# Two mixture-of-experts stages of a fused kernel: choosing tokens and running the experts in one block, token numbers made expert by expert, gates fetched with the rows

## The chip, the cores and the metric

The kernel runs on one core of a Trainium2 chip. The metric is the device time of the whole program in microseconds.

## The reference

The program is a chain of stages over 4,096 tokens of 128 numbers (8 sequences of 512): a small mixture of experts (moe0), a window attention, moe1, the stage ffn0, a long attention block with a dense network, and ffn1, which has the form of ffn0. The change touches ffn0 and ffn1 only. In the reference's layer each token gets scores for 8 experts, and each expert takes its 1,024 best tokens (capacity 2.0), which is what the kernel computes as follows:

```
xn     = layernorm(x)                          # 4096 x 128
score  = softmax(xn @ Wr)                      # 4096 x 8
for e in 8 experts:
    ids  = the 1024 tokens with the highest score[:, e]
    y    = gelu(xn[ids] @ W1[e] + b1[e]) @ W2[e] + b2[e]      # 128 -> 512 -> 128
    x[ids] += 0.5 * score[ids, e] * y
```

## The kernel before

Everything is float32 except small tables in bfloat16. A `Stage` is a block of code for all engines; at its end its semaphores are cleared and all engines meet at a barrier. Inside a stage each engine has its own instruction stream, and only semaphores order one engine against another. `Chain` is a helper with which an engine waits for the end of each of its own instructions before it issues the next.

A layer (`ffn` in `build`) is three stages. `norm_stage` normalises x, stores the rows in the DRAM tensor `xn_rows` and x itself in `acc_rows`, and makes the logits. `choose_tokens` (tiles named ffn0c_, ffn1c_) finds, for each expert, the score that exactly 1,024 tokens reach, by a search of 15 steps that settles two bits each. In a step VectorE counts, for three candidates, the scores that reach them (L689), TensorE sums the counts (L629), and VectorE keeps the digit (L693 to L695) and forms the next candidates (L686). After the search the tokens above and equal to the threshold are masked, their positions in the expert's list are counted by matrix products and scans on VectorE (`ranks`, L720 to L726), and a position is split into `hi` (0 to 7) and `lo` (0 to 127). One-hot tables of both (`fields`, `hot_lo`) are then multiplied on TensorE, 256 products of 128x128 by 40 columns (L650), which put token number and gate of each position in its place: `slot_id` and `slot_gate` of all 8 experts at once. The gate travels as three bfloat16 parts, whose tables GpSimd makes (L601).

`expert_mlps` (tiles ffn0m_, ffn1m_) then runs the experts. For each one GpSimd gathers 8 x 128 rows of `xn_rows` with indirect DMAs (L848), TensorE turns them (L916), multiplies by W1 (L925) and, after ScalarE's Gelu (L963), by W2 (L935); VectorE multiplies by the gate (L986), and GpSimd adds the rows into `acc_rows` with 8 indirect DMAs (L868), which I call scatters. An expert is two units of 512 tokens. The scatters of an expert are issued only when those of the expert before it have landed, as two experts may add to one row. GpSimd's queue is written by hand: the gathers of experts 0 to 2, and then by turns the scatters of expert e and the gathers of expert e + 3. With them it copies token numbers, gates and biases of each expert into small tiles (L843, L858), as the body of the hardware loop has fixed addresses.

## Time and profile before

| what | us |
|---|---|
| median of 3 runs | 1984.59 (1983.73 to 1992.0) |
| the profiled execution's own time | 2001.15 |
| its span, first to last instruction | 1999.5 |
| granted clock of TensorE, mean over the span | 0.832 of 2.4 GHz |

The span is what the profile's rows add up to. The profiled execution took 16.56 us more than the median, so a time for the median is worked out as a difference, made in the profile and taken from the median.

### The profile page before, as it was taken

The numbers are of one execution on the slowest core, as the hardware profiler recorded it, in microseconds if no ns is written. First come the engines' busy times: TensorE is split into PE (matmuls) and PEld (weight loads), VectorE is DVE, ScalarE is ACT, GpSimd is POOL, SyncE is SP. The second block draws the span as 40 slices with busy tenths as digits, with TensorE's granted clock in tenths as the row PEclk, the third lists the DMA queues.
The fourth block names the chain that finished last, engine by engine and source line by source line (L and its number), as shares of the span: only waits on it lengthen the run. The fifth ranks groups of instructions, "written<-read, shape, count | busy, mean of one in ns | idle before, by whom it ended". The sixth has DMA issues, their size and how long they took to land. (4 is left out here: it accounts for less than half of the span.)

```text
span 1999.5 us, 45280 instructions
## 1 busy us (share of the span) xinstructions
PE 1391.1 (70%) x14672; PEld 796.1 (40%) x14672; DVE 1012.5 (51%) x2593; ACT 808.4 (40%) x1401; POOL 764.5 (38%) x1215
## 2 busy tenths in 40 slices
PE   2865699996893039776175899884999783059773
PEld 1333234342341025454033566543664451036442
DVE  5466577774546771110654577475882326841110
ACT  1445377775451043111163677662552421142220
POOL 3441355554260047787011122101440100337885
PEclk9988699999896559888576999877998896569887
DMA  4006322220002013333263222052540011013333
GB/s 127 11 5 223 100 71 65 65 64 13 11 0 85 0 32 65 62 61 32 57 211 117 78 90 93 15 190 97 161 139 0 11 36 49 0 45 62 60 62 67
DMA packets 147373, 136.64 MB, mean 68 GB/s; under 512 B 17191, under 2 KB 134572, under 8 KB 147246
## 3 DMA queue, kind: packets, MB, share of 16 engines
q1 hardware_dynamic: 124750, 118.67, 18.8%
q0 software_dynamic: 22528, 16.79, 6.3%
q8 instruction: 49, 0.80, 0.2%
q14 instruction: 46, 0.38, 0.1%
HBM read 75.89 MB, written 60.82 MB: 68 GB/s over the span
## 5 line engine op out<-in xcount | busy, mean ns | idle before, releaser
L1640 DVE TENSOR_REDUCE attw_minus_max<-attw_banks 128x2 f32<-128x640 f32 (+1 forms) x192 | 178.5, 955 | 66.6 <-PE attw_banks L1415 61.9
L1617 ACT ACTIVATE attw_weights<-attw_banks 128x768 f32<-128x768 f32 (+1 forms) x192 | 165.0, 880 | 60.2 <-PE attw_banks L1449 57.6
L1640 DVE TENSOR_REDUCE two_minus_max<-two_banks 128x4 f32<-128x768 f32 x128 | 119.1, 953 | 77.5 <-PE two_banks L1415 77.4
L1378 POOL TENSOR_SCALAR_AFFINE_SELECT attw_weights<-attw_weights 128x512 f32<-128x512 f32 x192 | 117.6, 637 | 96.9 <-ACT attw_weights L1617 96.2
L1617 ACT ACTIVATE two_weights<-two_banks 128x768 f32<-128x768 f32 (+1 forms) x128 | 114.4, 918 | 42.7 <-PE two_banks L1415 42.2
L868 POOL DMA_INDIRECT acc_rows<-ffn1m_y,ffn1m_ids_added x64 | 100.4, 1569 | 22.0 <-issue 19.1
L868 POOL DMA_INDIRECT acc_rows<-ffn0m_y,ffn0m_ids_added x64 | 100.1, 1564 | 22.1 <-issue 19.4
L1430 PE MATMUL attw_banks<-attw_k_rows,attw_q_rows 64*64 64x320 bf16 (+1 forms) x1024 | 71.3, 313 | 39.1 <-DMA attw_k_rows<-k_stack 27.8
L963 ACT ACTIVATE ffn1m_hidden<-ffn1m_banks,ffn1m_b 128x512 f32<-128x512 f32 x64 | 41.7, 689 | 132.1 <-POOL ffn1m_b L858 106.0
L963 ACT ACTIVATE ffn0m_hidden<-ffn0m_banks,ffn0m_b 128x512 f32<-128x512 f32 x64 | 41.5, 689 | 132.2 <-POOL ffn0m_b L858 106.1
L925 PE MATMUL ffn1m_banks<-ffn1m_xgT,ffn1m_w 128*128 128x512 f32 x128 | 72.1, 715 | 32.2 <-ACT ffn1m_hidden L963 30.5
L925 PE MATMUL ffn0m_banks<-ffn0m_xgT,ffn0m_w 128*128 128x512 f32 x128 | 71.9, 714 | 32.3 <-ACT ffn0m_hidden L963 30.6
L1489 PE MATMUL attw_banks<-attw_weights,attw_values 128*32 128x384 f32 (+1 forms) x1024 | 89.7, 445 | 3.2 <-POOL attw_weights L1378 3.1
L1449 PE MATMUL attw_banks<-attw_q_rows,attw_k_rows 64*128 64x384 bf16 (+1 forms) x512 | 68.8, 306 | 7.9 <-DVE attw_minus_max L1640 6.9
L935 PE MATMUL ffn0m_banks<-ffn0m_w,ffn0m_hidden 128*128 128x128 f32 x512 | 72.6, 285 | 0.0
L935 PE MATMUL ffn1m_banks<-ffn1m_w,ffn1m_hidden 128*128 128x128 f32 x512 | 72.6, 285 | 0.0
L848 POOL DMA_INDIRECT ffn0m_xg<-xn_rows,ffn0m_ids_gathered x64 | 62.0, 969 | 23.3 <-issue 16.3
L848 POOL DMA_INDIRECT ffn1m_xg<-xn_rows,ffn1m_ids_gathered x64 | 61.9, 967 | 23.2 <-issue 15.7
L461 PE MATMUL moe1e_banks<-moe1e_we,moe1e_xT_tile 128*128 128x512 f32 x128 | 67.1, 607 | 0.0
L1923 ACT ACTIVATE two_weights<-two_banks 128x512 f32<-128x512 f32 x64 | 38.2, 597 | 71.1 <-PE two_banks L1849 71.1
L461 PE MATMUL moe0e_banks<-moe0e_we,moe0e_xT_tile 128*128 128x512 f32 x128 | 66.7, 602 | 0.0
L1489 PE MATMUL two_banks<-two_weights,two_values 128*32 128x256 f32 (+1 forms) x1024 | 64.6, 364 | 2.1 <-issue 2.1
(532 smaller groups left out, 3305.8 us busy)
## 6 DMA issues: line engine op xcount, KB each, us to landing
attw_q_rows<-q_stack SPq DMA_DIRECT2D x32, 256.0 KB, 2.8
attw_k_rows<-k_stack SPq DMA_DIRECT2D x32, 256.0 KB, 3.0
two_q_rows<-q_stack SPq DMA_DIRECT2D x32, 256.0 KB, 2.8
two_k_rows<-k_stack SPq DMA_DIRECT2D x32, 256.0 KB, 3.0
two_q_rows<-q_stack SPq DMA_DIRECT2D x64, 128.0 KB, 2.7
two_k_rows<-k_stack SPq DMA_DIRECT2D x64, 128.0 KB, 2.8
q_stack<-two_parts SPq DMA_DIRECT2D x16, 384.0 KB, 2.8
k_stack<-two_parts SPq DMA_DIRECT2D x16, 384.0 KB, 3.1
```

The lines of the kernel that those rows point to most:

```text
L461: mm = pe.matmul(bank, xT[:, k, :], we[:, 512 * h:512 * h + 512], start=False, stop=True)
L848: pool.indirect_dma_start(xg[:, u, k, :], None, xn_rows, bass.IndirectOffsetOnAxis(ap=ids_in[:, u, k:k + 1], axis=0)).then_inc(s_g[u][half ...
L868: pool.indirect_dma_start(acc_rows, bass.IndirectOffsetOnAxis(ap=ids_out[:, u, k:k + 1], axis=0), y[:, u, k, :], None, compute_op=ALU.add) ...
L925: pe.matmul(ps[:, 4 + c, :], w1[:, u, c * P:(c + 1) * P], xgT[:, m % 2, :], start=True, stop=True).then_inc(s_h, 1)
L935: pe.matmul(o, h[:, m % 2, c, k * P:(k + 1) * P], w2[:, u, c, :], start=(k == 0 and c == 0), stop=False, skip_group_check=True)
L963: act.activation(h[:, m % 2, c, :], ps[:, 4 + c, :], ACT.Gelu, bias=b1[:, u, c:c + 1])\
L1378: ins = pool.affine_select(out=o, in_=o, compare_op=ALU.is_ge, fill=0.0, base=0, pattern=[[0, 4], [over_q, P]], channel_multiplier=over_k)
L1430: pe.matmul(ps[64 * h:64 * h + 64, 2 * pair + hh, at:at + k1 - k0], qs[rows, g, prl, (2 * i + h) * H:(2 * i + h + 1) * H], ks[rows, g, prl ...
L1449: mm = pe.matmul(ps[part, 2 * pair + hh, at:at + q1 - q0], ks[rows, g, prl, keys], qs[rows, g, prl, q0:q1], start=(h not in begun), stop=F ...
L1489: mm = pe.matmul(p_oT[32 * hl:32 * hl + 32, q0:q1], vs[:, g, k, hl, :], pt[:, (g * U + 2 * call + prl) % NB, hh, at:at + q1 - q0], start=( ...
L1617: act.activation(pt[:, (g * U + n) % NB, :, 0:w], ps[:, 2 * pair:2 * pair + 2, 0:w], ACT.Exp, scale=SCALE).then_inc(s_exp, 1)
L1640: dve.tensor_reduce(nmax[:, g % 2, :, 4 * prl:4 * prl + 4][:, :, tiles], ps[:, 2 * pair:2 * pair + 2, 0:count * w].rearrange("p a (i w) -> ...
```

## The change

`choose_tokens` and `expert_mlps` become one function and one stage, `token_experts`. Inside it:

- `xn_rows` has 136 numbers in a row instead of 128: the 8 gates of the token stand behind its normalised values. SyncE stores them with one DMA of 4,096 pieces of 32 bytes, and VectorE reads the gate from the gathered row. GpSimd waits for that store before its first gather.
- The search loses an instruction a step: the kept digit and the next candidates come from one operation (L792), from a table of digits with four columns instead of three. The hardware loop is written out.
- The positions come from products alone. The 32 tile totals of each expert are turned into columns by a product with one column of ones, ScalarE spreads them, and products with the new constant tables `earlier_bf` and `same_bf` add what stands in earlier tiles and what the tokens above the threshold take up. The scans are gone. Tokens past place 1,024 get a `hi` that no table has.
- Position is now `hi` (0 to 15) times 64 plus `lo` (0 to 63). Tables and products are made for one expert at a time: 64 products of 128x64 by 16 columns each, 512 in all, with token number and no gate.
- The token numbers of expert e are ready (`s_ids`) before those of e + 1. GpSimd may gather after each; TensorE begins to turn rows only when all eight are done, as the banks are shared.
- GpSimd makes no copies between its DMAs, as everything is written out without a loop and the tiles are read in place.

The core of the diff (the rest of `token_experts` keeps the form of what it replaces):

```diff
-                pool.iota(C["digit_1_2_3"][:, :], pattern=[[1, 3]], base=1, channel_multiplier=0,
+                pool.iota(C["digit_0_to_3"][:, :], pattern=[[1, 4]], base=0, channel_multiplier=0,
...
+                step(pool.affine_select(out=C["earlier_bf"][:, :], in_=C["same_bf"][:, :], compare_op=ALU.is_ge,
+                                        fill=0.0, base=-1, pattern=[[1, P]], channel_multiplier=-1))
...
-def choose_tokens(nc, C, name, logits, cap, slot_id, slot_gate):
+def token_experts(nc, C, name, logits, x, xn_rows, sums, W1, b1col, W2, bias_at, out=None):
...
+            @block.sync
+            def _(sp):
...
+                for e in range(2):
+                    weights(e)
+                sp.wait_ge(s_gate, 1)
+                sp.dma_start(xn_rows[:, D:ROW].rearrange("(t p) e -> p t e", p=P), gate[:, :, :]).then_inc(s_gates, 16)
+                for e in range(E - 2):
+                    sp.wait_ge(s_y, 2 * e + 2)
+                    weights(e + 2)
...
+                def gather(e):
+                    pool.wait_ge(s_ids, e + 1)
+                    for k in range(HI):
+                        pool.indirect_dma_start(
+                            xg[:, e % G, k, :], None, xn_rows,
+                            bass.IndirectOffsetOnAxis(ap=ids[:, e, k:k + 1], axis=0)).then_inc(s_g[e % G][k // 4], 16)
+
+                def scatter(e):
+                    if e:
+                        pool.wait_ge(s_sc[e - 1], HI * 16)
+                    for k in range(HI):
+                        if k % 4 == 0:
+                            pool.wait_ge(s_yev, 2 * e + k // 4 + 1)
+                        pool.indirect_dma_start(
+                            sums, bass.IndirectOffsetOnAxis(ap=ids[:, e, k:k + 1], axis=0),
+                            y[:, e % 2, k, :], None, compute_op=ALU.add).then_inc(s_sc[e], 16)
+
+                pool.wait_ge(s_gates, 16)
+                for e in range(G):
+                    gather(e)
+                for e in range(E):
+                    scatter(e)
+                    if e + G < E:
+                        gather(e + G)
...
+                for e in range(E):
+                    if e >= 2:
+                        act.wait_ge(s_hot, e - 1)
+                    act.activation(lo_wide[:, e % 2, :, :], spread(lo_bf[:, e, :], LO, 2), ACT.Copy).then_inc(s_wide, 1)
...
+                for e in range(E):
+                    pe.wait_ge(s_fields, e // 2 + 1)
+                    pe.wait_ge(s_hot, e + 1)
+                    if e >= 2:
+                        pe.wait_ge(s_ids, e - 1)
+                    for t in range(nt):
+                        for v in range(2):
+                            mm = pe.matmul(p_got[e % 2][LO * v:LO * v + LO, :, :], hot_lo[:, e % 2, t, :],
+                                           fields[:, e // 2 % 2, :, v:16:2, (e % 2) * nt + t],
+                                           start=(t == 0), stop=False, skip_group_check=True)
+                    mm.then_inc(s_pick, 1)
...
+                pe.wait_ge(s_ids, E)
+                transposes(0)
...
+                    step(dve.scalar_tensor_tensor(cand[:, (n + 1) % 2, :], C["digit_i"][:, n + 1, :], tried[:, 0:1],
+                                                  add[:, :].broadcast_to([P, 4]), ALU.bitwise_or, ALU.bitwise_or))
...
+                    step(dve.scalar_tensor_tensor(place[:, n, :, :].rearrange(flat), p_pos[n],
+                                                  LO - 1.0, mask[:, n, :, :].rearrange(flat), ALU.add, ALU.mult))
...
+                for e in range(E):
+                    if e % 2 == 0:
+                        columns(e // 2)
+                    dve.wait_ge(s_wide, e + 1)
+                    if e >= 2:
+                        dve.wait_ge(s_pick, e - 1)
+                    dve.tensor_tensor(hot_lo[:, e % 2, :, :], spread(lo_no[:, :], nt, 1), lo_wide[:, e % 2, :, :],
+                                      ALU.is_equal).then_inc(s_hot, 1)
+                    if e:
+                        expert_ids(e - 1)
+                expert_ids(E - 1)
...
-        xn_rows = nc.dram_tensor("xn_rows", [nt * P, D], F32, kind="Internal").ap()
+        xn_rows = nc.dram_tensor("xn_rows", [nt * P, D + 8], F32, kind="Internal").ap()
```

Three places of the instruction order show it. The first is GpSimd's queue from the first gather of ffn0 on. Before, the copies into `ids_gathered`, `ids_added`, `gate` and `b` stand between the DMAs, and the loop's body repeats from the second branch on:

```order
L843 COPY ffn0m_ids_gathered<-ffn0S_slot_id 128x8
L848 DMA ffn0m_xg<-xn_rows,ffn0m_ids_gathered 128x128 x8
L858 COPY ffn0m_ids_added<-ffn0S_slot_id 128x8
L858 COPY ffn0m_gate<-ffn0S_slot_gate 128x8
L858 COPY ffn0m_b<-ffn0S_b1col 128x4
...
L868 DMA acc_rows<-ffn0m_y,ffn0m_ids_added 4096x128 x8
...
L843 COPY ffn0m_ids_gathered<-ffn0S_slot_id 128x8
L845 REGISTER_ALU
L848 DMA ffn0m_xg<-xn_rows,ffn0m_ids_gathered 128x128 x4
L875 ISA
L858 ISA
L858 COPY ffn0m_ids_added<-ffn0S_slot_id 128x8
```

Now the same queue, from its tables of numbers to the first scatters (L639) and the gathers behind them. Between DMAs nothing stands, and the first 24 gathers are in one piece:

```order
L614 IOTA ffn0m_token_in_tile 128x1
L616 IOTA ffn0m_lo_number 128x64
L617 IOTA ffn0m_tile_number 128x64
L618 IOTA ffn0m_hi_number 128x1024
L622 COPY ffn0m_score<-ffn0m_score_groups 128x8x16 x2
L623 TENSOR_SCALAR ffn0m_gate<-ffn0m_score 128x256
L629 DMA ffn0m_xg<-xn_rows,ffn0m_ids 128x136 x24
L639 DMA acc_rows<-ffn0m_y,ffn0m_ids 4096x128 x8
L629 DMA ffn0m_xg<-xn_rows,ffn0m_ids 128x136 x8
```

The second place is one step of the search on VectorE. Before, with the loop's register work (the ISA rows are waits and semaphore steps):

```order
L686 TENSOR_TENSOR ffn0c_candidates<-ffn0c_found,all_digit_int 128x3
L30 ISA
L689 TENSOR_SCALAR ffn0c_hit,ffn0c_counts<-ffn0c_score_T,ffn0c_candidates 128x256 x3
L691 REGISTER_ALU
L693 REGISTER_ALU
L693 SCALAR_TENSOR_TENSOR ffn0c_digits_kept<-ffn0c_banks,all_digit 128x3
L30 REGISTER_ALU
L694 TENSOR_REDUCE ffn0c_digit_kept<-ffn0c_digits_kept 128x1
L30 REGISTER_ALU
L695 TENSOR_TENSOR ffn0c_found<-ffn0c_found,ffn0c_digit_kept 128x1
L30 REGISTER_ALU
L686 ISA
```

Now; three small operations stand between one set of counts and the next instead of four:

```order
L786 TENSOR_SCALAR ffn0m_hit,ffn0m_counts<-ffn0m_score_T,ffn0m_candidates 128x256 x3
L789 SCALAR_TENSOR_TENSOR ffn0m_digits_kept<-ffn0m_banks,all_digit 128x3
L791 TENSOR_REDUCE ffn0m_digit_kept<-ffn0m_digits_kept 128x1
L792 SCALAR_TENSOR_TENSOR ffn0m_candidates<-all_digit_int,ffn0m_candidates,ffn0m_digit_kept 128x4
L786 TENSOR_SCALAR ffn0m_hit,ffn0m_counts<-ffn0m_score_T,ffn0m_candidates 128x256 x3
```

The third place is VectorE from the table of `hi` to the token numbers. Before, the tables of all experts come first, then 32 tables `hot_lo` of 1,024 columns (four of them shown), and the numbers of all experts at the end:

```order
L745 TENSOR_TENSOR ffn0c_hot_hi<-ffn0c_hi,ffn0c_hi_number 128x2048
L748 TENSOR_SCALAR ffn0c_fields<-ffn0c_hot_hi,ffn0c_token_in_tile 128x2048
L759 TENSOR_TENSOR ffn0c_hot_lo<-ffn0c_lo_number,ffn0c_lo_wide 128x1024 x3
L759 TENSOR_TENSOR ffn0c_hot_lo<-ffn0c_lo_number,ffn0c_lo_bf 128x1024
...
L761 COPY ffn0c_got<-ffn0c_banks 128x320
L762 SCALAR_TENSOR_TENSOR ffn0S_slot_id<-ffn0c_got 128x64
L764 TENSOR_TENSOR ffn0c_got<-ffn0c_got 128x8x8
L765 TENSOR_TENSOR ffn0c_got<-ffn0c_got 128x8x8
L766 TENSOR_SCALAR ffn0S_slot_gate<-ffn0c_got 128x64
```

Now two tables `hot_lo` of 2,048 columns are made and the numbers of expert 0 are taken out; then the tables of the next two experts follow (L825 to L827):

```order
L825 TENSOR_TENSOR ffn0m_hot_hi<-ffn0m_hi_bf,ffn0m_hi_number 128x1024
L826 TENSOR_SCALAR ffn0m_fields<-ffn0m_hot_hi,ffn0m_token_in_tile 128x1024
L827 TENSOR_TENSOR ffn0m_fields<-ffn0m_hot_hi,ffn0m_tile_number 128x1024
L843 TENSOR_TENSOR ffn0m_hot_lo<-ffn0m_lo_number,ffn0m_lo_wide 128x2048 x2
L832 COPY ffn0m_picked<-ffn0m_banks 128x16
L833 SCALAR_TENSOR_TENSOR ffn0m_ids<-ffn0m_picked 128x8
L825 TENSOR_TENSOR ffn0m_hot_hi<-ffn0m_hi_bf,ffn0m_hi_number 128x1024
L826 TENSOR_SCALAR ffn0m_fields<-ffn0m_hot_hi,ffn0m_token_in_tile 128x1024
L827 TENSOR_TENSOR ffn0m_fields<-ffn0m_hot_hi,ffn0m_tile_number 128x1024
L843 TENSOR_TENSOR ffn0m_hot_lo<-ffn0m_lo_number,ffn0m_lo_wide 128x2048
L832 COPY ffn0m_picked<-ffn0m_banks 128x16
L833 SCALAR_TENSOR_TENSOR ffn0m_ids<-ffn0m_picked 128x8
```

## Rows read from the trace of the kernel before

**Rows 1.** The page's head.
```profile
span 1999.5 us, 45280 instructions
```

**Rows 2.** Busy time by stretch: length, each engine with its count, clock, DMA share, GB/s.
```profile
631.00:737.00 106.00, 19.32 (x280) 13.09 (x280) 87.72 (x238) 25.47 (x26) 20.05 (x13) 0.51 0.00 1
...
1669.00:1774.00 105.00, 19.32 (x280) 13.10 (x280) 87.54 (x237) 25.46 (x26) 20.06 (x13) 0.51 0.00 0
1774.00:1990.00 216.00, 155.97 (x768) 103.63 (x768) 22.13 (x32) 42.96 (x65) 167.15 (x159) 0.84 0.36 59
```

**Rows 3.** The page's costliest groups, GpSimd's scatters and gathers of ffn1m.
```profile
L868 POOL DMA_INDIRECT acc_rows<-ffn1m_y,ffn1m_ids_added x64 | 100.4, 1569 | 22.0 <-issue 19.1
...
L848 POOL DMA_INDIRECT ffn1m_xg<-xn_rows,ffn1m_ids_gathered x64 | 61.9, 967 | 23.2 <-issue 15.7
```

**Rows 4.** Timeline of GpSimd in ffn1m: start, duration, idle before and its releaser.
```profile
1774.83 1.04 POOL L848 DMA_INDIRECT ffn1m_xg<-xn_rows,ffn1m_ids_gathered  x1 [0.92 <-POOL ffn1m_ids_gathered L843]
...
1807.37 1.63 POOL L868 DMA_INDIRECT acc_rows<-ffn1m_y,ffn1m_ids_added  x1 [0.30 <-issue]
...
1833.69 1.62 POOL L868 DMA_INDIRECT acc_rows<-ffn1m_y,ffn1m_ids_added  x1 [0.31 <-issue]
...
1973.61 1.56 POOL L868 DMA_INDIRECT acc_rows<-ffn1m_y,ffn1m_ids_added  x1 [2.68 <-DMA acc_rows<-ffn1m_y,ffn1m_ids_added]
...
1986.67 1.56 POOL L868 DMA_INDIRECT acc_rows<-ffn1m_y,ffn1m_ids_added  x1 [0.30 <-issue]
```

**Rows 5.** Timeline of VectorE in the search of ffn1c.
```profile
1675.91 0.48 DVE L689 TENSOR_SCALAR_CACHE_REDUCE ffn1c_hit<-ffn1c_score_T,ffn1c_candidates 128x256 bf16<-128x256 f32 x1
...
1677.57 0.16 DVE L693 SCALAR_TENSOR_TENSOR ffn1c_digits_kept<-ffn1c_banks,all_digit 128x3 uint32<-128x3 f32 x1 [0.37 <-PE ffn1c_banks L629]
...
1677.95 0.16 DVE L695 TENSOR_TENSOR ffn1c_found<-ffn1c_found,ffn1c_digit_kept 128x1 uint32<-128x1 uint32 x1
...
1678.46 0.48 DVE L689 TENSOR_SCALAR_CACHE_REDUCE ffn1c_hit<-ffn1c_score_T,ffn1c_candidates 128x256 bf16<-128x256 f32 x1
...
1714.58 0.15 DVE L698 TENSOR_SCALAR ffn1c_halves_int<-ffn1c_found 128x1 uint32<-128x1 uint32 x1 [0.21 <-DVE ffn1c_found L695]
```

**Rows 6.** Timeline of ffn1c ahead of and behind the search.
```profile
1672.25 0.61 DVE L665 TENSOR_TENSOR ffn1c_score<-ffn1c_exps,ffn1c_top 128x256 f32<-128x256 f32 x1
...
1673.57 0.69 PE L622 MATMUL ffn1c_banks<-all_ident,ffn1c_score_groups 128*128 128x128 f32 x2 [5.02 <-DVE ffn1c_score_groups L669]
...
1717.18 0.43 DVE L709 TENSOR_TENSOR ffn1c_equal<-ffn1c_score,ffn1c_threshold 128x256 bf16<-128x256 f32 x1
...
1729.49 0.29 DVE L743 TENSOR_SCALAR ffn1c_lo_bf<-ffn1c_lo 128x256 bf16<-128x256 f32 x1
```

**Rows 7.** Timeline of ffn1c from the wide copies to the picks.
```profile
1729.82 3.89 ACT L614 ACTIVATE ffn1c_lo_wide<-ffn1c_lo_bf 128x1024 bf16<-128x1024 bf16 x4 [58.45 <-DVE ffn1c_lo_bf L743]
...
1732.02 0.75 DVE L748 TENSOR_SCALAR ffn1c_fields<-ffn1c_hot_hi,ffn1c_token_in_tile 128x2048 bf16<-128x2048 bf16 x1
...
1732.69 12.68 DVE L759 TENSOR_TENSOR ffn1c_hot_lo<-ffn1c_lo_number,ffn1c_lo_wide 128x1024 bf16<-128x1024 bf16 x3
...
1748.96 1.53 PE L650 MATMUL ffn1c_banks<-ffn1c_fields,ffn1c_hot_lo 128*128 128x40 bf16 x32 [25.14 <-POOL ffn1c_fields L601]
...
1749.90 1.88 DVE L759 TENSOR_TENSOR ffn1c_hot_lo<-ffn1c_lo_number,ffn1c_lo_wide 128x1024 bf16<-128x1024 bf16 x3
...
1750.64 0.45 PE L650 MATMUL ffn1c_banks<-ffn1c_fields,ffn1c_hot_lo 128*128 128x40 bf16 x8 [0.16 <-DVE ffn1c_hot_lo L759]
```

**Rows 8.** Timeline of TensorE and VectorE at the start of ffn1m.
```profile
1781.95 1.11 PE L916 MATMUL ffn1m_banks<-all_ident,ffn1m_xg 128*128 128x128 f32 x4 [10.87 <-DMA ffn1m_xg<-xn_rows,ffn1m_ids_gathered]
...
1799.77 0.69 DVE L986 TENSOR_TENSOR ffn1m_y<-ffn1m_banks,ffn1m_gate 128x512 f32<-128x512 f32 x1 [4.13 <-PE ffn1m_banks L937]
...
1808.52 0.69 DVE L986 TENSOR_TENSOR ffn1m_y<-ffn1m_banks,ffn1m_gate 128x512 f32<-128x512 f32 x1 [4.04 <-PE ffn1m_banks L937]
```

**Rows 9.** DMA issues by line: count, KB each, median us to landing.
```profile
acc_rows<-all_x SPq DMA_DIRECT2D x2, 2048.0 KB, 8.7
```

## What the change is predicted to do

> **What bounds the kernel now.** I read the busy times by stretch first. The two layers repeat each other: choosing takes 106 us in ffn0 and 105 us in ffn1, and the experts of ffn1 take 216 us [rows 2]. While tokens are chosen, VectorE is busy 87.5 of 105 us and the others hardly. While the experts run, GpSimd is busy 167 of 216 us, TensorE 156 us, VectorE 22 us [rows 2]. The group of costliest instructions says what GpSimd does: 64 scatters at a mean of 1.57 us and 64 gathers at 0.97 us, and ahead of nearly each one an idle time "issue" of 0.30 us [rows 3, 4], which is the queue's own step from one DMA to the next. So a scatter costs 1.87 us, a gather 1.27 us, and the 128 of a layer 201 us: GpSimd is the bound of the experts, and TensorE, whose units follow each other in 8.75 us (1799.77 to 1808.52) [rows 8] against 13 us of GpSimd's time, waits for it.
>
> The timeline then gives the dates of ffn1 on which the sum stands: search from 1675.91 to 1714.58 [rows 5], lo_bf ready at 1729.78 [rows 6], first gather at 1774.83, first scatter at 1807.37, end of the last one at 1986.67 + 1.56 = 1988.23 [rows 4]. Between 1729.78 and 1774.83 all tables are made and multiplied; between first gather and first scatter GpSimd gathers three experts. I follow two dates through the change, the first scatter and the last.
>
> **The search.** Ahead of it, one product on VectorE (0.61 us) takes the place of two, and the memsets go. Scores ready at 1672.25 + 0.61 = 1672.9, turned by TensorE in 0.69 [rows 6], copied in some 0.45 (256 elements take 0.43 in L709 [rows 6]): counts begin at 1674.15 instead of 1675.91. A step took 2.55 us (1675.91 to 1678.46), and with the end of each loop body (1714.58 - 1675.91) / 15 = 2.58. Now the operation at 1677.95 makes the next candidates itself, and the counts start 0.20 behind it, at 1678.15: 2.24 us a step, 33.6 for 15, end at 1707.75, 6.8 us earlier [rows 5]. GpSimd's three copies and scalings meanwhile are hidden under these 34 us.
>
> **Positions.** Behind the search one cast of 0.2 us goes, so L709's successor ends at 1717.18 + 0.43 - 7.0 = 1710.6. From there before, 12.2 us to lo_bf (two scans and a chain of small operations). Now: totals on TensorE 0.2, spread by ScalarE at 0.4 (a wide copy of 1,024 elements takes 0.97 [rows 7], so this is the bound above for 256), the last products 0.4, then two operations of 0.43 and two of 0.29 on VectorE [rows 6] with their gaps: 2.8 us. I call T the time at which lo_bf is ready: T = 1713.4, 16.4 us earlier.
>
> **Token numbers, expert by expert.** Prices: a wide copy on ScalarE, now of 2,048 elements, costs between the 0.97 of 1,024 (3.89 / 4) and twice that; I take 1.8, which lies beside the products in any case; `hot_lo` of 1,024 took 1.88 / 3 = 0.63 when GpSimd was idle, so 2,048 take 1.2. The `hi` table and its two fields, 1,024 each, take 0.63 + 0.45 + 0.63 (the scaling of 2,048 took 0.75), with gaps 1.8 for two experts. The numbers of one expert come out in two small operations, 0.45. The product of 128x64 by 16 columns is not in the trace. Its nearest row is the 128x128 by 40: 32 took 1.53 us and 8 took 0.45, so 24 more cost 1.08, 0.045 each [rows 7]. I take 0.045, 2.9 us for 64. Beside this, the Trainium skill ("TensorE: Matmul & The Clock Gate", section "Wait — 56ns, not 53.3ns?") states that starts of small matmuls never come closer than about 25 ns; by that floor an expert would take 1.6 us and the whole sum would come to about 1873.
>
> The chain: `hi` parts and tables until T + 2.5, hot_lo(0) until T + 3.7, products 2.9, numbers 0.45: the first gather can start at T + 7.2. After that each pair of experts costs VectorE's tables 1.8, one hot_lo 1.2, products 2.9 and numbers 0.45, 6.35 us, as the other expert of the pair lies inside. The last number is there at T + 29.1.
>
> GpSimd starts gathering at T + 7.2 = 1720.6 instead of 1774.83, and 24 gathers of 1.27 end at T + 37.7. TensorE starts turning at T + 29.2. From the first turn to the first scaled unit before: 1781.95 to 1799.77 + 0.69, 18.5 us [rows 8]; the same chain stands now. So the first scatter can start at T + 47.8 = 1761.2, 46.2 us before 1807.37. GpSimd now idles 10 us between its gathers and this scatter: what was late there was the gathers, and what is late next is TensorE's first unit.
>
> The gates' store must land before the first gather. It is queued behind four weight loads on SyncE's queue and has from about 1675 to 1720.6, 45 us. The nearest transfer of as many pieces is x into acc_rows, 4,096 of 512 bytes, 8.7 us [rows 9]. It is hidden even at five times that; without cover it would cost its own duration on the first gather.
>
> **The tail.** Before, from first scatter to the end 1988.23 - 1807.37 = 180.9 us, with a period of 26.3 (1807.37 to 1833.69) [rows 4], against 8 x 1.87 + 8 x 1.27 = 25.1 for DMAs alone: the copies cost 1.2 us an expert. Now 64 scatters 119.7, the 40 gathers that remain 50.8, two landing waits of 2.68 as at 1973.61 [rows 4] ahead of experts 6 and 7, and 1.3 once, as the second unit comes 8.75 behind the first and four scatters last only 7.5. Sum 177.2, 3.7 less. In steady state every unit is ready: 25.1 us of GpSimd an expert against 17.5 of TensorE.
>
> Nothing else is on the path. Stores of xn_rows at a pitch of 544 bytes have as many pieces as before; from nothing to a doubling of one of eight stores, about 1.1 us a layer by the rate of the x store [rows 9]. I take nothing. The 544-byte gathers issue as many rows and I take the old price (a rival below). The new constants lie under the start's DMAs. A loop less means that code is fetched once and straight; no row prices that, and the old picks were straight code too, so nothing.
>
> **Sum.** 46.2 + 3.7 = 49.9 us a layer, 99.8 for two. Against the profiled execution's own 2001.15 that is 1901.4; its 16.56 us over the median are not the change's, so I predict 1984.6 - 99.8 = **1884.8 us**, with a span of about 1899.7 instead of 1999.5 [rows 1]. Its own range: products at 0.025 (the far end below would be nothing) to 0.056 (8 in 0.45 [rows 7]) move the date of the last number by -6 to +3.6 a layer, small gaps left out by 2: 1870 to 1896.
>
> **Rivals.**
>
> *VectorE and GpSimd hold each other up.* While GpSimd made its tables, the first three hot_lo took 12.68 us instead of 1.88 [rows 7]: each waited for a whole instruction of GpSimd. Now gathers run beside 12 two-input operations of VectorE (6 hot_lo, 6 of the `hi` tables) between first gather and last number. If each waits for one gather, 0.97 [rows 3], the last number comes 11.6 us later: gain 38.3 a layer, 1908. Against it: a gather reads little from SBUF, and GpSimd itself has 10 us to give. No row has such a pair. By the Trainium skill ("SBUF — State Buffer", section "Who interferes with whom") a two-input VectorE operation contends with GpSimd instructions that read SBUF, while descriptor writing needs the other half of the port; a gather that counts as a reader would give this 1908, and one that only writes the 1885.
>
> *Gathers of 544 bytes cost more.* Nothing but the row's length changes, and a scatter, which costs 1.87, shows that a row can cost more. The 10 us of idle time absorb some: at x more a gather the layer loses 64x - 10. At the scatter's price (x = 0.6) 28.4 are lost, 1942.
>
> *The other side: a row is issued as two pieces, at twice the price of a gather (x = 1.27).* The place is GpSimd's queue in the experts, now with 64 gathers at 2.54: 71.3 lost against 49.9 gained, 21.4 slower a layer, 2027. It decides from x = 0.94. For it: the row no longer is a power of two. Against: one index, one source range, one destination range a row.
>
> *The small products don't pipeline.* At 0.1 us a product the experts' numbers come from TensorE alone, 8 x 6.4: the last number at T + 55.4, gain 23.6 a layer, 1937. From 0.146 on nothing is gained. The rows show 0.045 for larger ones.
>
> *The change doesn't do what it says:* the gates' store, or another wait ahead of the first gather, holds it until about 1775, and the early numbers bring nothing: then the first scatter is at 1775 + 30.5 = 1805.5 and only 5.6 us a layer are won, 1973; and with a store longer still, no change. The store would need 100 us, twelve times the nearest row.
>
> **Chances.** Forecast 0.55 (1870 to 1896), mutual hold-up 0.22, dearer gathers 0.06, slow products 0.07, held gathers or no change 0.05, slower 0.05. The range from 1868 to 1926 takes in the first two and leaves out about 0.2. What a measurement of this kernel can tell from no change is about 0.5%, 10 us. Faster 0.92, same 0.03, slower 0.05.
>
> **What would show it.** Right: a step of the search at 2.24 us; lo_bf 16 us earlier; the first gather some 8 us behind it; eight sets of products, 64 each, in about 26 us; gathers still at 0.97; an idle stretch of GpSimd of some 10 us ahead of its first scatter, released by VectorE's scaling; a period of 25.1. Wrong: hot_lo far over 1.2 us beside gathers, gathers over 1 us, or a wait for the gates' DMA ahead of the first gather. The prediction falls if experts become bound by TensorE, or if the products take over 6 us an expert.

## The result and the profile after

| what | before | after |
|---|---|---|
| median, us | 1987.82 (4 runs, 1983.73 to 1992.0) | 1880.02 (4 runs, 1877.94 to 1885.18) |
| ratio to before, 95% interval | | 0.9461 (0.943 to 0.9493) |
| profiled execution, us | 2001.15 | 1877.94 |
| its span, us; clock | 1999.5; 0.832 | 1876.2; 0.854 |
| ffn1, counts' stage start to end of last scatter | 1669.68 to 1988.23: 318.55 | 1601.58 to 1864.99: 263.41 |

The change made the kernel 107.8 us faster by the medians; 99.8 were forecast, and the time of 1880.0 lies 4.8 below the 1884.8. The two layers gave 55.1 us each, 110.3 in the two traces; the rest of the traces' difference lies outside the layers (last experiment). Below, T is the moment at which `lo_bf` is ready, as in the prediction.

The busy times by stretch of ffn1m, from its start to T, from T to the first scatter, and to the end of the last (columns as in [rows 2]):

```profile
1601.58:1644.88 43.30, 5.74 (x31) 3.15 (x31) 33.70 (x155) 2.41 (x4) 3.07 (x7) 0.52 0.12 27
1644.88:1690.41 45.53, 32.48 (x579) 24.66 (x580) 22.91 (x43) 21.61 (x17) 25.91 (x24) 0.63 0.16 39
1690.41:1864.99 174.58, 137.20 (x703) 96.58 (x701) 19.36 (x28) 38.49 (x56) 138.57 (x104) 0.89 0.40 58
```

In the second stretch the gathers and TensorE's first unit now share the time with the making of the numbers, where before GpSimd's DMAs began only behind the last number. GpSimd is busy 25.9 us of it. In the third it is still the bound: 138.6 us busy in 104 DMAs, and 0.30 us ahead of nearly each. The page's groups answer to [rows 3]: a scatter costs what it did, a gather 0.04 us more on the mean.

```profile
L639 POOL DMA_INDIRECT acc_rows<-ffn1m_y,ffn1m_ids x64 | 100.2, 1566 | 29.2 <-issue 18.0
...
L629 POOL DMA_INDIRECT ffn1m_xg<-xn_rows,ffn1m_ids x64 | 64.3, 1004 | 64.6 <-DVE ffn1m_ids L833 45.5
```

GpSimd's timeline in ffn1m answers to [rows 4]:

```profile
1652.10 1.28 POOL L629 DMA_INDIRECT ffn1m_xg<-xn_rows,ffn1m_ids  x1 [45.45 <-DVE ffn1m_ids L833]
1653.68 1.76 POOL L629 DMA_INDIRECT ffn1m_xg<-xn_rows,ffn1m_ids  x1 [0.30 <-issue]
...
1684.07 0.94 POOL L629 DMA_INDIRECT ffn1m_xg<-xn_rows,ffn1m_ids  x1 [0.30 <-issue]
1690.41 1.63 POOL L639 DMA_INDIRECT acc_rows<-ffn1m_y,ffn1m_ids  x1 [5.40 <-DVE ffn1m_y L860]
...
1699.27 1.55 POOL L639 DMA_INDIRECT acc_rows<-ffn1m_y,ffn1m_ids  x1 [1.63 <-DVE ffn1m_y L860]
...
1716.81 1.63 POOL L639 DMA_INDIRECT acc_rows<-ffn1m_y,ffn1m_ids  x1 [0.30 <-issue]
...
1741.90 1.63 POOL L639 DMA_INDIRECT acc_rows<-ffn1m_y,ffn1m_ids  x1 [0.30 <-issue]
...
1833.89 1.56 POOL L639 DMA_INDIRECT acc_rows<-ffn1m_y,ffn1m_ids  x1 [2.04 <-DMA acc_rows<-ffn1m_y,ffn1m_ids]
...
1863.43 1.56 POOL L639 DMA_INDIRECT acc_rows<-ffn1m_y,ffn1m_ids  x1 [0.30 <-issue]
```

The first gather comes at T + 7.2 and the first scatter at T + 45.5, behind an idle stretch of 5.4 us that VectorE's scaling ends. A period is 1741.90 - 1716.81 = 25.1 us. VectorE's timeline, answering to [rows 5 to 7] (a step of the search, then T, then a table beside the gathers and the last number), and TensorE's:

```profile
1620.87 0.16 DVE L789 SCALAR_TENSOR_TENSOR ffn1m_digits_kept<-ffn1m_banks,all_digit 128x3 uint32<-128x3 f32 x1 [0.28 <-PE ffn1m_banks L682]
...
1621.26 0.22 DVE L792 SCALAR_TENSOR_TENSOR ffn1m_candidates<-all_digit_int,ffn1m_candidates,ffn1m_digit_kept 128x4 uint32<-128x4 uint32 x1
...
1623.09 0.16 DVE L789 SCALAR_TENSOR_TENSOR ffn1m_digits_kept<-ffn1m_banks,all_digit 128x3 uint32<-128x3 f32 x1 [0.28 <-PE ffn1m_banks L682]
...
1644.59 0.29 DVE L815 CAST ffn1m_lo_bf<-ffn1m_lo_int 128x256 bf16<-128x256 uint32 x1
...
1653.39 1.22 DVE L843 TENSOR_TENSOR ffn1m_hot_lo<-ffn1m_lo_number,ffn1m_lo_wide 128x2048 bf16<-128x2048 bf16 x1 [0.22 <-DVE ffn1m_fields L827]
...
1670.69 0.17 DVE L833 SCALAR_TENSOR_TENSOR ffn1m_ids<-ffn1m_picked 128x8 uint32<-128x8 f32 x1
```

```profile
1654.72 3.63 PE L715 MATMUL ffn1m_banks<-ffn1m_fields,ffn1m_hot_lo 128*64 128x16 bf16 x128 [2.23 <-issue]
1660.57 3.72 PE L715 MATMUL ffn1m_banks<-ffn1m_fields,ffn1m_hot_lo 128*64 128x16 bf16 x128 [2.22 <-issue]
...
1670.91 1.11 PE L726 MATMUL ffn1m_banks<-all_ident,ffn1m_xg 128*128 128x128 f32 x4 [0.54 <-DVE ffn1m_ids L833]
1672.96 6.30 PE L737 MATMUL ffn1m_banks<-ffn1m_xgT,ffn1m_w 128*128 128x512 f32 x8 [0.94 <-DVE ffn1m_xgT L853]
```

A step takes 2.22 us. 128 products of two experts take 3.6 to 3.85 us, 0.028 to 0.030 each. A pair of experts costs 5.9 us (1654.72 to 1660.57); the last number is there at T + 26.0, and TensorE's first turn starts at once.

### The profile page after: what moved, and what is told of

It reads as the page before. It is cut to its first block and busy times, and to the rows that moved or that the text cites. A ratio compares the mean times of both kernels' runs of the same rounds, so it can differ in the third digit from the quotient of the medians.

```text
span 1876.2 us, 45184 instructions
## 1 busy us (share of the span) xinstructions
PE 1381.5 (74%) x15198; PEld 807.8 (43%) x15198; DVE 946.0 (50%) x2503; ACT 797.2 (42%) x1373; POOL 727.3 (39%) x1145
## 5 line engine op out<-in xcount | busy, mean ns | idle before, releaser
L639 POOL DMA_INDIRECT acc_rows<-ffn0m_y,ffn0m_ids x64 | 100.2, 1565 | 29.4 <-issue 18.0
L639 POOL DMA_INDIRECT acc_rows<-ffn1m_y,ffn1m_ids x64 | 100.2, 1566 | 29.2 <-issue 18.0
L670 ACT ACTIVATE ffn1m_hidden<-ffn1m_banks,ffn1S_b1col 128x512 f32<-128x512 f32 x64 | 44.0, 687 | 125.7 <-PE ffn1m_banks L737 125.7
L670 ACT ACTIVATE ffn0m_hidden<-ffn0m_banks,ffn0S_b1col 128x512 f32<-128x512 f32 x64 | 44.0, 687 | 125.5 <-PE ffn0m_banks L737 125.5
L629 POOL DMA_INDIRECT ffn1m_xg<-xn_rows,ffn1m_ids x64 | 64.3, 1004 | 64.6 <-DVE ffn1m_ids L833 45.5
L629 POOL DMA_INDIRECT ffn0m_xg<-xn_rows,ffn0m_ids x64 | 64.0, 1000 | 64.7 <-DVE ffn0m_ids L833 45.5
L749 PE MATMUL ffn0m_banks<-ffn0m_w,ffn0m_hidden 128*128 128x128 f32 x512 | 80.3, 305 | 0.0
L749 PE MATMUL ffn1m_banks<-ffn1m_w,ffn1m_hidden 128*128 128x128 f32 x512 | 80.2, 305 | 0.0
L749 PEld LDWEIGHTS ffn0m_banks<-ffn0m_w,ffn0m_hidden 128*128 128x128 f32 x512 | 69.1, 209 | 4.1 <-issue 0.5
L749 PEld LDWEIGHTS ffn1m_banks<-ffn1m_w,ffn1m_hidden 128*128 128x128 f32 x512 | 69.0, 209 | 4.1 <-issue 0.5
```

Source lines behind the costliest of these rows:

```text
L629: pool.indirect_dma_start(xg[:, e % G, k, :], None, xn_rows, bass.IndirectOffsetOnAxis(ap=ids[:, e, k:k + 1], axis=0)).then_inc(s_g[e % G] ...
L639: pool.indirect_dma_start(sums, bass.IndirectOffsetOnAxis(ap=ids[:, e, k:k + 1], axis=0), y[:, e % 2, k, :], None, compute_op=ALU.add).the ...
L670: act.activation(h[:, n % 2, c, :], ps[:, 4 + c, :], ACT.Gelu, bias=b1col[:, n // 2, c:c + 1])\
L749: pe.matmul(o, h[:, g, c, k * P:(k + 1) * P], w2[:, e % 2, c, :], start=(k == 0 and c == 0), stop=False, skip_group_check=True)
```

## The experiments

My theory: a layer's time is the path search, T, last number, TensorE's first unit, and from there GpSimd's queue; the gain is that gathers now run under the making of the numbers. All kernels change the one after. A ratio is to the kernel before as it ran beside the kernel in question; its medians there run from 1987.0 to 1994.7 us, so ratios compare better than microseconds. Besides them I give dates within a layer, from one trace of each kernel and of ffn1m where nothing else is said: where the code is the same they repeat within some 1.2 us, while the total does not (below). Where the interval of a ratio overlaps that of the changed kernel, the dates alone carry the reading. The changed kernel again, beside other builds:

> The changed kernel itself, to stand beside the next three on one chip: 1880 us, all dates as in its first profile.

1880.42 us, ratio 0.9455 (0.9422 to 0.9487); its last scatter ends at T + 219.7 (220.1 in the first profile).

**All numbers first.** `+ pool.wait_ge(s_ids, E)` ahead of the first gather.

> GpSimd waits for the numbers of all eight experts before its first gather; nothing else is changed. Theory A (the gain is that the gathers run while the numbers are still being made, and behind them GpSimd's own queue is the bound): the first gather goes from 7.2 us behind lo_bf to about 27; 24 gathers at 0.94 + 0.30 us end at about 57, TensorE's first unit is ready before that, so the first scatter comes at about 57 behind lo_bf instead of 45.5; the wait of 1.6 us for the second unit goes. That is 10 us a layer, about 1900 us. Theory B (what counts is only when the last number is there, since TensorE waits for it anyway, and the gathers beside it buy nothing): at most 2 us a layer, about 1882 us. Theory C (gathers and VectorE's tables hold each other up): the tables become shorter than their 1.23 us now.

1906.48 us, ratio 0.9563 (0.9519 to 0.9607), where the changed kernel has 0.9461. The first scatter is at T + 57.0 and the layer ends 10.1 us later (ffn0m 9.8). Theory A of this run holds, but it makes the last clause of my theory too wide: of the 55 us a layer, 10 hang on the overlap of gathers and numbers, the rest not. The rest can be read from the traces:

| stretch of ffn1 | us won | how it is known |
|---|---|---|
| ahead of T | 16.8 | dates: 1.8 ahead of the counts, 5.4 in the search, 9.6 in the positions |
| T to the first gather, if it waits for all numbers | 18.2 | 45.05 before, 26.9 in this run |
| from there to the first scatter | 2.5 | 32.5 before, 30.1 in this run |
| the overlap | 11.4 | first scatter at T + 57.0 here, T + 45.5 in the changed kernel; 1.3 of it is lost again in waits behind it |
| from the first scatter to the end | 6.3 | 180.9 before, 174.6 |

So the largest part of what is won behind T is that the numbers themselves are made faster. Before, the first three `hot_lo` took 12.68 us beside GpSimd's tables, and the first product waited for the last of these until 1748.96 [rows 7]. The changed kernel makes no tables on GpSimd ahead of the numbers, and its `hot_lo` have half as many elements. No run takes these two apart, and none puts the old positions back.

Its 24 first gathers, now beside no tables of VectorE, against the same 24 of the changed kernel (group rows: count, busy, mean ns):

```profile
L629 POOL DMA_INDIRECT ffn1m_xg<-xn_rows,ffn1m_ids x24 | 22.8, 948 | 72.2 <-DVE ffn1m_ids L834 65.1 <-issue 7.0
```

```profile
L629 POOL DMA_INDIRECT ffn1m_xg<-xn_rows,ffn1m_ids x24 | 25.9, 1080 | 52.5 <-DVE ffn1m_ids L833 45.5 <-issue 7.0
```

So the gathers are 3.1 us longer in all when they run beside the making of the numbers, which the idle time ahead of the first scatter absorbs; `hot_lo` is 1.23 with or without gathers. Theory C fails. That it is VectorE which stretches them, and not ScalarE's wide copies or TensorE's products, is read from two gathers of the changed kernel: the first stands beside a `hot_lo` (1666.74 to 1667.97) with ScalarE idle, the second beside TensorE's products alone.

```profile
1667.54 1.24 POOL L629 DMA_INDIRECT ffn1m_xg<-xn_rows,ffn1m_ids  x1 [0.30 <-issue]
1669.09 0.94 POOL L629 DMA_INDIRECT ffn1m_xg<-xn_rows,ffn1m_ids  x1 [0.31 <-issue]
```

**Products twice.**

```
-                    for t in range(nt):
+                    for t in 2 * list(range(nt)):
```

> Each expert's 64 small products are issued twice (the second pass starts over, so the numbers stay the same). Measured so far: 128 products take 3.6 to 3.85 us, 0.028 each. Theory A (the path to the first scatter runs over the last number and TensorE's first unit, GpSimd's gathers have 5.4 us to spare): an expert's set takes 3.7 us, a pair of experts 7.6 instead of 5.9, the last number comes 8 to 9 us later and the first scatter the same: 8.5 us a layer, about 1897 us. Theory B (the gathers are the path): the gathers of the three first experts need only numbers 0 to 2, which come 2 to 5 us later; behind the spare time less than 1 us a layer is lost, about 1881 us.

1899.69 us, ratio 0.9522 (0.9481 to 0.9563). The last number moved from T + 26.0 to 35.7, the first scatter from T + 45.5 to 55.2 (ffn0m: 8.6 and 7.7 later). Theory A: the last number is on the path, nearly one for one.

**Copies back on GpSimd.**

```
+    pool.tensor_copy(ids_in[:, e, :], ids[:, e, :]).then_inc(s_copy, 1)
...
+        pool.tensor_copy(ids_out[:, e, :], ids[:, e, :]).then_inc(s_copy, 1)
...
+            pool.tensor_copy(spare[:, m, :], gate[:, m, :]).then_inc(s_copy, 1)
```

> Four small copies on GpSimd an expert are put back, with a wait behind each, at the places where they stood before: the numbers for the gathers ahead of an expert's gathers, the numbers for the scatters and two more copies of eight elements in their middle. Theory A (copies cost 1.2 us an expert, and only where the queue has no idle time): the three experts gathered ahead of the first scatter cost 3.6 us that the idle 5.4 us absorb, the five others 6.0 us a layer: about +12 us, 1892. Rival (the copies are most of what was won in the experts): 2.5 us and more an expert, so 12 us a layer and more, 1905 and above.

1888.35 us, ratio 0.9471 (0.9432 to 0.951). The first scatter did not move, though GpSimd's idle time ahead of it fell from 5.4 to 2.3 us; the layer ends 4.7 us later, 0.94 for each of the five experts behind it (forecast 1.2). The copies were a small part of the gain.

**Four operations a step.**

```
+    step(dve.tensor_tensor(found_[...], tried[:, 0:1], add[:, :], ALU.bitwise_or))
+    step(dve.tensor_tensor(cand[...], found_[...].broadcast_to([P, 4]), C["digit_i"][:, n + 1, :], ALU.bitwise_or))
```

> The step of the search gets its fourth operation back: the found digits are joined first and the next candidates made from them, still in straight code. Theory A (the operation and the wait for it are paid in each of the 15 steps): from 0.20 us by the operation's own length to 0.34 us by the difference of the two traces (2.55 to 2.21), 3 to 5 us a layer, 1886 to 1890 us. Rival (the step was shortened by the straight code and the waits, not by the operation): a step stays at 2.2 us, 1880 us.

1888.9 us, ratio 0.9476 (0.9436 to 0.9516), not to be told from the changed kernel by time. By the timeline:

```profile
1622.01 0.16 DVE L789 SCALAR_TENSOR_TENSOR ffn1m_digits_kept<-ffn1m_banks,all_digit 128x3 uint32<-128x3 f32 x1 [0.28 <-PE ffn1m_banks L682]
...
1624.36 0.16 DVE L789 SCALAR_TENSOR_TENSOR ffn1m_digits_kept<-ffn1m_banks,all_digit 128x3 uint32<-128x3 f32 x1 [0.28 <-PE ffn1m_banks L682]
```

A step takes 2.35 us: the operation is worth 0.13, 2.0 us a layer, less than either end of what I expected. Of the 0.33 by which a step shrank since [rows 5], the other 0.20 are there with four operations too: the wait for TensorE is 0.28 instead of 0.37, and a gap of some 0.1 ahead of the candidates is gone. The loop written out is what is left to explain them; no run puts the loop back.

**Two buffers instead of three** (`G = 2`).

> Two experts are gathered ahead instead of three; nothing else is changed. Theory A (GpSimd's queue is the bound from the first scatter on, and that scatter is set by TensorE): the first scatter stays at 45.5 us behind lo_bf, GpSimd idles about 15.5 us ahead of it instead of 5.4; one set of eight gathers more lies behind it, 10.0 us, and one landing wait of 1.9 us goes, as a gather set now stands between scatters 5 and 6: 8.2 us a layer, about 1896 us. Rival (the third buffer only moves waiting about): no change, 1880 us. Other rival (with two buffers TensorE gets its tokens too late, and scatters wait for the units in each period of 25.1 us): over 12 us a layer, over 1904 us.

1968.06 us, ratio 0.9889 (0.9843 to 0.9935). The first scatter stayed, as theory A has it, but the layer ends 41.9 us later (ffn0m 41.3): the second rival, with over three times its least price. Its TensorE and GpSimd:

```profile
1754.91 1.12 PE L726 MATMUL ffn1m_banks<-all_ident,ffn1m_xg 128*128 128x128 f32 x4 [11.17 <-DMA ffn1m_xg<-xn_rows,ffn1m_ids]
1755.82 1.91 PE L749 MATMUL ffn1m_banks<-ffn1m_w,ffn1m_hidden 128*128 128x128 f32 x8
```

```profile
1763.14 1.62 POOL L639 DMA_INDIRECT acc_rows<-ffn1m_y,ffn1m_ids  x1 [4.79 <-DVE ffn1m_y L860]
...
1771.48 1.55 POOL L639 DMA_INDIRECT acc_rows<-ffn1m_y,ffn1m_ids  x1 [1.08 <-DVE ffn1m_y L860]
```

TensorE waits 11.2 us for tokens of expert 2 with the second product of expert 1, for which all is ready, queued behind that turn. Those tokens are gathered only after the scatters of expert 0, and scatters 1 wait for that product. The kernel before had two buffers and refilled one as soon as its tokens were turned. The gates now lie in the gathered rows, so a buffer is held until the scaling: the third buffer is what pays for that. To test the mechanism, the same with TensorE in another order (VectorE's copies and scalings follow it):

```
-    transposes(0)
-    for n: first(n); transposes(n + 1); second(n - 1)
+    for n: transposes(n); first(n); second(n)
```

> Two experts gathered ahead instead of three, as in the run with two buffers that took 1968 us, and now TensorE takes each unit through (turn, first, second product) before it turns the next one. Theory A (with two buffers a second product stood behind the turn of the next expert's tokens, which are gathered only behind the scatters that this product feeds): the waits of 4.8 and 1.1 us in each period go, the period is back at 25.1 to 26, one set of gathers more stands behind the first scatter than with three buffers: 5 to 9 us a layer more than the changed kernel, 1890 to 1900 us. Rival (two buffers are too few whatever the order, since the tokens land too late): it stays at 1960 to 1970 us.

1893.27 us, ratio 0.9502 (0.9468 to 0.9537); no wait for a unit any more in the periods behind the first, layer end T + 226.4, 6.3 more than the changed kernel. So some 36 of the 42 us came from the order; what is left is the set of gathers that two buffers leave behind the first scatter. With three buffers the same order:

> Three buffers as in the changed kernel, and TensorE takes each unit through before it turns the next. Theory A (GpSimd's queue alone sets the period, TensorE has room): the first unit is no longer mixed with the second one's first product, some 4 to 5 us earlier, so the first scatter comes just behind the 24 gathers, at about 41 us behind lo_bf; the second unit comes 11 to 12 us behind the first and four scatters last 7.5, so 4 us are waited for there instead of 1.6: 2 us a layer less than the changed kernel, about 1876 us. Rival (in this order TensorE needs over 25.1 us for two units and becomes the bound): slower than 1880 us.

1877.63 us, ratio 0.9424 (0.9389 to 0.9458), first scatter at T + 40.9, layer end T + 217.7: 2.4 us less, as theory A has it. In this order of TensorE the third buffer is worth 8.7 us a layer (226.4 against 217.7).

**Tables on GpSimd.** Four multiplications of 128x2048 ahead of the first gather.

> GpSimd multiplies two spare tables of 2,048 elements four times, ahead of its first gather and beside VectorE's tables. Theory A (an operation of GpSimd with two inputs from SBUF holds VectorE's two-input operations up, a gather does not): a hot_lo or hi table that falls beside such a multiplication takes over twice its 1.23 or 0.69 us, or as long as the multiplication itself, while those beside gathers stay at 1.23 and 0.69. Rival (the 12.68 us for three tables in the kernel before had another cause): all stay at 1.23 and 0.69. The gathers start later by what the multiplications take; the total says nothing.

1916.29 us, one run. The timelines of GpSimd and VectorE:

```profile
1673.04 18.20 POOL L647 TENSOR_TENSOR ffn1m_spare<-ffn1m_spare 128x2048 bf16<-128x2048 bf16 x4 [38.82 <-DVE ffn1m_hot_lo L848]
```

```profile
1675.15 2.81 DVE L838 SCALAR_TENSOR_TENSOR ffn1m_ids<-ffn1m_picked 128x8 uint32<-128x8 f32 x1
1678.00 0.69 DVE L830 TENSOR_TENSOR ffn1m_hot_hi<-ffn1m_hi_bf,ffn1m_hi_number 128x1024 bf16<-128x1024 bf16 x1
1678.72 4.15 DVE L831 TENSOR_SCALAR ffn1m_fields<-ffn1m_hot_hi,ffn1m_token_in_tile 128x1024 bf16<-128x1024 bf16 x1
1682.91 4.42 DVE L832 TENSOR_TENSOR ffn1m_fields<-ffn1m_hot_hi,ffn1m_tile_number 128x1024 bf16<-128x1024 bf16 x1
1687.55 4.76 DVE L848 TENSOR_TENSOR ffn1m_hot_lo<-ffn1m_lo_number,ffn1m_lo_wide 128x2048 bf16<-128x2048 bf16 x1 [0.22 <-DVE ffn1m_fields L832]
```

Theory A: operations of 0.17, 0.49, 0.69 and 1.23 us took 2.8 to 4.8, about the rest of one multiplication of 4.55 (18.20 / 4); the one at 1678.00 slipped between two. The tables beside gathers kept 1.23 and 0.69 to 0.75. The three `hot_lo` of [rows 7], 12.68 us beside GpSimd's tables, show the same.

**TensorE's first unit early.** The small products use banks 1 and 3, and TensorE takes the first unit between them (shortened; VectorE's copies and scalings follow this order):

```
+    for e in range(5): picks(e)
+    transposes(0); picks(5); first(0); picks(6); picks(7)
+    transposes(1); second(0)
```

> TensorE turns and multiplies the first unit as soon as its tokens are there, between the small products of experts 4 to 7; the products use two other banks for that. Theory A (the first scatter waits for TensorE's first unit, which waits for the last number): the first scatter comes when the 24 gathers end, 5.4 us earlier, and the wait of 1.6 us for the second unit goes as well: 7 us a layer, about 1866 us. Rival (what TensorE does in between only makes the numbers late, or the gathers are slowed by it, so the bound moves but the date stays): no change within 2 us, 1880 us.

1874.93 us, ratio 0.9424 (0.9393 to 0.9456). The first scatter follows the last of the 24 gathers:

```profile
1692.87 0.94 POOL L629 DMA_INDIRECT ffn1m_xg<-xn_rows,ffn1m_ids  x1 [0.30 <-issue]
1694.12 1.63 POOL L639 DMA_INDIRECT acc_rows<-ffn1m_y,ffn1m_ids  x1 [0.30 <-issue]
```

That is T + 40.6, and the layer ends at T + 213.9, 6.2 us earlier (forecast 7). The medians show less than the 12 us of two layers, 5.5, and the intervals overlap. On top of it, the gathers of experts 6 and 7 cut in halves:

> As the run before, and the gathers of experts 6 and 7 are cut in halves so that one half stands between scatters 5 and 6 as well; only scatter 7 still waits for the landing of the one before it. Theory A (a landing wait of 1.9 us is paid where two scatter sets follow each other directly): 1.9 us a layer less than the run before, about 1862 us. Rival (TensorE gets the last half of expert 7 too late, or the wait reappears ahead of scatter 7): same as the run before, or slower.

1868.0 us, ratio 0.9396 (0.9364 to 0.9427), but the layer ends at T + 215.2, 1.3 us later than without the cut (ffn0m 1.7); in ffn0m:

```profile
867.19 1.55 POOL L639 DMA_INDIRECT acc_rows<-ffn0m_y,ffn0m_ids  x1 [3.49 <-DVE ffn0m_y L872]
```

```profile
857.74 0.66 PE L727 MATMUL ffn0m_banks<-all_ident,ffn0m_xg 128*128 128x128 f32 x4 [3.06 <-DMA ffn0m_xg<-xn_rows,ffn0m_ids]
...
859.66 2.08 PE L750 MATMUL ffn0m_banks<-ffn0m_w,ffn0m_hidden 128*128 128x128 f32 x8
```

The rival: a landing wait of 2.0 went and one of 3.5 for TensorE came (1.8 in ffn1m), again a second product behind the turn of late tokens. The late tokens are not all of it: behind those 3.06 us without work TensorE's granted clock was 0.57 (858.24 to 866.10), and eight products took 2.08 us instead of 1.16, which makes most of the 3.49. The time fell all the same, by less than its uncertainty; in the two traces the code between the layers took 708.8 us instead of 723.6. Hence the last version:

> The version that the runs so far point to: TensorE starts its first unit between the small products, as in the run that had this alone; every later unit is taken through before the next is turned, so that no second product stands behind the turn of tokens that come late; and only the gathers of expert 7 are cut in halves, one between scatters 4 and 5, one between scatters 5 and 6. Theory A (GpSimd's queue is the bound and all that is left above its DMAs is idle time): the first scatter at 40.3 us behind lo_bf, no wait for its second half, only the landing wait ahead of scatter 7 is left; the last scatter ends at 211.8 instead of 213.7 in the run with the early unit and 220.1 in the changed kernel: 8.3 us a layer less than the changed kernel, about 1864 us. Rival (a landing or a unit is late again at scatters 6 or 7, as in the run with the split gathers): 213.7 or more a layer, 1868 us or more.

1866.17 us, ratio 0.9364 (0.9329 to 0.9399): it beats both kernels. The layer ends at T + 212.2, 7.9 us before the changed kernel's; one landing wait of 2.0 us (ffn0m 2.1) is the only one left.

**What differs outside the layers.** Stretch from the first layer's last scatter to the second layer's counts, in the changed kernel run again and in the one with the early unit, which share this code:

```profile
895.62:1600.23 704.61, 550.31 (x8314) 349.54 (x8314) 407.68 (x1052) 340.18 (x532) 122.09 (x328) 0.86 0.30 97
```

```profile
891.14:1614.69 723.55, 570.01 (x8314) 359.12 (x8314) 406.67 (x1051) 339.87 (x532) 121.75 (x327) 0.84 0.30 94
```

The same 8,314 products take 550 and 570 us of TensorE at a granted clock of 0.86 and 0.84: 19 us, more than most experiments are worth. It need not be a property of the build: six executions of the changed kernel alone took 1872.39 to 1886.28 us, the first trace is that of the fastest of them, and the second that of the second slowest of six (1868.57 to 1881.62). The profiled execution of before had its share of it: its span is 123.3 us above the one after, of which the layers explain 110.3.

## Why the prediction was right

TensorE's first unit, from its first turn to the end of its scaling, before and after (columns as in [rows 2]):

```profile
1781.95:1800.46 18.51, 16.81 (x66) 9.95 (x67) 2.76 (x4) 6.63 (x9) 13.54 (x22) 0.85 0.17 48
```

```profile
1670.91:1690.13 19.22, 17.50 (x66) 10.24 (x67) 2.76 (x4) 5.50 (x8) 10.76 (x12) 0.81 0.19 46
```

- **Search and positions.** Step 2.24 forecast, 2.22 measured; T 16.4 us earlier forecast, 60.1 - 43.3 = 16.8 measured. The size of a step was right, its reason only in part: the operation I removed is worth 0.13, and the rest came without it.
- **First gather** at T + 7.2: exact, though by two misses that cancel: products took 1.85 and not 2.9 an expert, and 0.9 us pass between the number and the gather, which I had left out.
- **Last number.** The step that missed most: products of 128x64 by 16 columns cost 0.028 us, not the 0.045 of the nearest row. A pair took 5.9 instead of 6.35, most of it VectorE's own tables. Last number at T + 26.0 instead of 29.1. The Trainium skill's floor of about 25 ns between starts ("TensorE: Matmul & The Clock Gate", section "Wait — 56ns, not 53.3ns?") agrees with this trace's 0.028 us, at a granted clock of 0.50.
- **First unit** 19.2 us from turn to scaled unit instead of 18.5, and 0.3 more to the scatter: the 8 first products took 6.30 us instead of 5.45. TensorE's granted clock is 0.81 instead of 0.85; I had taken the chain as unchanged. First scatter at T + 45.5 instead of 47.8; gain up to here 48.9 instead of 46.2.
- **Idle ahead of it** 5.4 and not 10: the scatter came 2.3 earlier and the gathers, stretched by VectorE, ended 2.4 later.
- **Tail** 174.6 instead of 177.2: landing waits 2.04 and 1.88 instead of 2.68, and DMAs follow each other in 1.86 and 1.25 where I had 1.87 and 1.27. The period of 25.1 is exact.
- **Sum** 48.9 + 6.3 = 55.1 a layer instead of 49.9. That is 10.4 more for two layers; the medians' difference exceeds my 99.8 by 8.0, which is the same within its interval of some 6 us either way. The time missed by less, 4.8, since the median of before rose by 3.2 to 1987.8: that part is luck. Of the sum, the last number was mis-sized most; that it and TensorE's first unit set the first scatter, and GpSimd's queue what follows, is what the runs bear out.
- **Rivals.** The mutual hold-up is real beside tensor operations of GpSimd and one-sided beside gathers: they stretch, VectorE doesn't. Of the Trainium skill's two cases ("SBUF — State Buffer", section "Who interferes with whom"), the one with a gather as a writer only, which a two-input operation does not contend with, fits `hot_lo` at 1.23 us; it does not fit the gathers, which grew from 0.94 to up to 1.76 us beside it, and there the measurement decides. Dearer gathers: none, as with 544-byte rows they take 0.94 alone. The gates' store landed in 4.5 us, 41 us ahead of the first gather.
- **Not priced:** the third buffer. I took the queue's order as given; without the buffer, and with TensorE's order as it is, 41.9 us a layer, three quarters of the gain, would have gone.

## What to carry to other kernels

Where a stage makes eight results and the next takes them one by one, hand them over singly, and ask which engine then waits for the last one: here TensorE did without need, and 6 us a layer lay there. When data ride along in a buffer, look how much longer that holds the buffer, and what on an in-order engine is queued behind the wait for its refill. Judge a change of a few microseconds by dates inside its stage when the clock moves the rest by 20.

## What the runs showed of the hardware

- Operations of VectorE with two inputs took 2.8 to 4.8 us beside GpSimd's multiplications of 4.55 us, and so did a bfloat16 scaling of one table (4.15 instead of 0.49). Beside indirect gathers they kept their 0.69 and 1.23 us, and the gathers grew from 0.94 to up to 1.76.
- A small product of 128x64 by 16 columns costs 0.028 to 0.030 us on TensorE at a granted clock of 0.50 (1.2 GHz), in sets of 128.
- From the end of the first numbers on VectorE (1651.20) to the start of the first gather 0.9 us pass; between gathers it is 0.30.
- Behind 3.06 us without work the granted clock of TensorE was 0.57 over 7.9 us, and eight float32 products of 128x128 by 128 took 2.08 us instead of 1.16.
